# Output products directly behind the scores, dense pieces last, and denominators two steps later

### What is the reference?

```python
xn  = layernorm(x)
qkv = xn @ w_qkv                       # 16 heads of 64
q,k = rotary(q), rotary(k)             # half of the heads
s   = q k^T / 8 + decay + causal       # decay: -|i-j|/xi, half of the heads
att = (softmax(s) @ v) @ w_o
gate = softmax(xn @ gate_w.T)          # 8 experts
ffn = xn @ weight.T + 1/16 * sum_e gate_e * lora_V_e (lora_U_e xn)
y   = x + att * silu(ffn)
```

### What was edited?

In TensorE's program for two steps the two output products move from behind the dense pieces to a place ahead of them. In ScalarE's program `log_den` moves from step 1 of the next pair to step 3, `inverse_den` from step 3 (step 1 for c = 0) to step 5 (step 3). In VectorE's program `normalize` moves from step 4 to step 6 for c > 0 where ScalarE inverts. Nothing else is touched; the pairs that VectorE inverts keep their steps.

```diff
             if s + 2 < NSTEP:
                 scores(s + 2)
                 scores(s + 3)
+            attend(s)
+            attend(s + 1)
             while done < PIECES_BY[s + 1]:
                 next(fill)
                 done += 1
-            attend(s)
-            attend(s + 1)
...
-            if t == 1 and s > 1 and not reciprocal_on_dve(NPAIR * c + p - 1):
+            if t == 3 and s > 3 and not reciprocal_on_dve(NPAIR * c + p - 1):
                 log_den(NPAIR * c + p - 1)
-            if t == (3 if c else 1) and s > 3 and not reciprocal_on_dve(NPAIR * c + p - 1):
+            if t == (5 if c else 3) and s > 3 and not reciprocal_on_dve(NPAIR * c + p - 1):
                 inverse_den(NPAIR * c + p - 1)
...
-            if t == (NORM_T if reciprocal_on_dve(NPAIR * c + p - 1) else 4 if c else 3) and s > 3:
+            if t == (NORM_T if reciprocal_on_dve(NPAIR * c + p - 1) else 6 if c else 3) and s > 3:
                 normalize(NPAIR * c + p - 1)
```

### Where does the old version spend its time?

How to read it: one execution, slowest core, us unless ns; L and a number is a source line. 1 busy time by engine, 2 the same in 40 slices (tenths; PEclk the granted TensorE clock), 3 DMA queues, 4 the chain that set the end, 5 groups by cost and what they waited for, 6 DMA issues and landing times.

```text
span 644.3 us, 14693 instructions; the slowest of 8 cores (640.5 to 644.3 us)
## 1 busy us (share of the span) xinstructions
PE 566.7 (88%) x5152; PEld 264.8 (41%) x5152; DVE 359.1 (56%) x680; ACT 368.5 (57%) x458; POOL 68.6 (11%) x153
## 2 busy tenths in 40 slices
PE   1878888798989899989988998999999999997793
PEld 0444444344434344434443444444444444443341
DVE  6558689865665533253353226565665856564555
ACT  2222422345658667868777787665756766575440
POOL 3100100010000110001010000001000000000004
PEclk9998999989979999999999999999999999999897
DMA  8999702330101000005107011222222252110003
GB/s 178 163 215 182 174 18 50 70 95 2 33 12 24 17 2 2 1 2 99 34 3 134 2 34 38 70 69 68 73 82 68 77 208 87 50 36 6 0 3 131
DMA packets 27434, 42.01 MB, mean 65 GB/s; under 512 B 16722, under 2 KB 16850, under 8 KB 26852
## 3 DMA queue, kind: packets, MB, share of 16 engines
q1 hardware_dynamic: 24880, 29.63, 15.7%
q0 software_dynamic: 2016, 11.03, 10.4%
q10 hardware_dynamic: 468, 0.42, 0.2%
HBM read 40.03 MB, written 8.39 MB: 75 GB/s over the span
## 4 chain that ended last, share of the span: by engine, by line
PE 64%; DVE 14%; issue 11%; ACT 6%; DMA 2%; DVEq 1%; ACTq 0%; SPq 0%
PE psF L412 36%; PE psO L530 14%; PE psS L505 10%; ACT P L628 5%; PE psS L511 4%; DVE rot L720 2%; DVE rot L725 2%; DVE oc L807 2%; DVE oc L806 1%; DMA QO<-x 1%; PE psF L413 1%; DMA tgT<-tg 1%; DVE VA L699 1%; DVE wv L749 1%; DVE oc L812 1%
## 5 line engine op out<-in xcount | busy, mean ns | idle before, releaser
L628 ACT ACTIVATE P<-psS,biasc 128x1024 bf16<-128x1024 f32 (+1 forms) x320 | 298.6, 981 | 108.0 <-PE psS L505 54.4
L412 PE MATMUL psF<-xnT,wqk 128*64 128x512 bf16 x512 | 129.8, 396 | 7.3 <-DVE QO L721 2.5
L505 PE MATMUL psS<-QO,KT 64*128 64x512 bf16 (+3 forms) x640 | 105.7, 353 | 28.4 <-ACT P L628 26.4
L413 PE MATMUL psF<-xnT,wqk 128*64 128x512 bf16 x512 | 130.0, 396 | 0.0
L530 PE MATMUL psO<-P,VA 128*64 128x512 bf16 (+3 forms) x640 | 113.2, 352 | 1.1 <-DVE oc L806 1.1
L530 PE MATMUL psO<-P,ones 128*64 128x512 bf16 (+3 forms) x640 | 111.2, 352 | 0.6 <-DVE oc L807 0.6
L900 POOL TENSOR_SCALAR_AFFINE_SELECT P<-P 128x256 bf16<-128x256 bf16 x128 | 51.5, 412 | 536.3 <-ACT P L628 536.2
L412 PEld LDWEIGHTS psF<-xnT,wqk 128*64 128x64 bf16 x512 | 52.0, 113 | 67.3 <-issue 33.1
L505 PEld LDWEIGHTS psS<-QO,KT 64*128 64x128 bf16 x640 | 29.8, 93 | 105.8 <-issue 97.8
L412 PE MATMUL psF<-wqk,xnT 128*64 128x512 bf16 x256 | 65.5, 382 | 5.8 <-DVE wv L749 3.8
L412 PE MATMUL psF<-wqk,QO 128*64 128x512 bf16 x256 | 65.5, 392 | 3.7 <-DVE QO L824 2.7
(11 more groups left out here) (94 smaller groups left out, 668.0 us busy)
## 6 DMA issues: line engine op xcount, KB each, us to landing
wv<-x SPq DMA_DIRECT2D x12, 512.0 KB, 3.8
y<-wv SPq DMA_DIRECT2D x24, 256.0 KB, 2.1
QO<-x SPq DMA_DIRECT2D x8, 512.0 KB, 7.2
KT<-x SPq DMA_DIRECT2D x8, 512.0 KB, 6.8
wqk<-w_qk POOLq DMA_DIRECT2D x8, 512.0 KB, 23.5
wv<-w_v POOLq DMA_DIRECT2D x2, 1024.0 KB, 26.1
wqk<-w_ffT POOLq DMA_DIRECT2D x1, 2048.0 KB, 14.8
wqk<-w_o POOLq DMA_DIRECT2D x1, 2048.0 KB, 15.2
```

Source lines behind the costliest of these rows:

```text
L412: tensor.matmul(out[0:64, :], weights[:, 0:64], moving, start=start, stop=stop)
L413: return tensor.matmul(out[64:128, :], weights[:, 64:128], moving, start=start, stop=stop)
L505: mm = tensor.matmul(psS[:, lo + pre:lo + 512], KT[rows, kt:kt + 128], QO[rows, q + pre:q + 512], start=True, stop=not decay)
L628: scalar.activation(dst[:, :, pre:512], src[:, :, pre:512], AF.Exp, bias=biasc[:, 0:1], scale=0.125).then_inc(a_exp, 1)
```

### How long did it take before?

| | before |
|---|---|
| time, median of 3 runs | 644.77 us (643.95 to 685.53) |
| profiled execution, its own time | 645.85 us |
| span of its slowest core (core 5) | 644.3 us |
| span of the other cores | 640.5 to 644.2 us |
| TensorE matmul busy | 566.7 us (88%) |
| VectorE busy | 359.1 us (56%) |
| ScalarE busy | 368.5 us (57%) |
| GpSimd busy | 68.6 us (11%) |
| chain that ended last | TensorE 64%, VectorE 14%, issue 11%, ScalarE 6% |

### Did it help?

Change in run time: +8.2%.

The changed kernel is slower: 1.082 times the time of before (95% interval 1.0765 to 1.0873), 698.6 us in the profiled execution against 645.85 us. The median of its first four runs, 705.85 us, contains two in which one die ran at a lower clock, and the ratio leaves these out. The spans are 697.1 us (core 0) and 644.3 us (core 5 before): 52.8 us more.

A forecast was written before the change was run, and what follows sets the result against it. The prediction took TensorE, busy for 88% of the span, to bound the kernel. Its terms, 31 - 9 - 2.7 - 4, summed to about +15 us, giving 660 us with a range from 643 to 674.

The forecast's parts named there:

- The stall at each end of a pair in chunk 0: TensorE's wait for an eviction, normalize and a copy, partly covered by scores: 2 us for each of 8 ends.
- the forecast's own terms for a rotary unit: At pair ends: rotary eviction 2.4 us first to last operation, normalize 0.6, copy about 0.6, some 0.5 of scores as cover.
- The ends of chunk 1: TensorE's wait for an eviction and a copy at pair ends of chunk 1: 1.2 us each.
- 31 were forecast: New TensorE waits at the pair ends of all chunks, 5 us of them after chunk 1: 31 us added.
- 9 us for Exps: TensorE's waits for Exps, 26.4 us in all, shrink as ScalarE's Ln stops waiting for copies: 9 us given back.
- 2.7 us for the last normalize: TensorE's wait for the last normalize is covered by the final fill: 2.7 us given back.
- the credit of 4 us for eviction waits: VectorE catches up during the new stalls, sparing TensorE some 4 us of waits for evictions.

### Why was the prediction wrong?

The forecast was 660 us with a range to 674, slower by 15 us; the kernel became 53 us slower. The direction and the main mechanism held: **the copies out of `psO` queue on VectorE behind the evictions of the fill that now comes after the last output products, and TensorE waits for them where `psO` passes from one pair of heads to the next.** TensorE waited 41.2 us there, 1.7 before. With those copies moved ahead of the evictions (and in the first two chunks the `normalize` that has to precede them), and TensorE's order left as changed, the kernel took 652.4 us, 1.009 of before instead of 1.082. Three steps of the sum failed.

- *The stall at each end of a pair in chunk 0, put at 2 us (an eviction, `normalize` and a copy, less the scores).* It was 3.0 us on average: the waits at the eight ends add up to 24.3 us, not 16, with up to 5.2 us at one. At an end with 4.86 us VectorE was still on the unit before the last when the fill ended, so the rest of one rotary eviction, a whole one and `normalize` stood ahead of the copy. Even without that rest the forecast's own terms for a rotary unit (2.4, 0.6 and 0.6 us, less 0.5) add up to 3.1 us, and `normalize`, put at 0.6 us, holds the copy back 0.79 by the distance of the starts. The ends of chunk 1, put at 9.6 us, had 11.0. In all the waits grew by 39.5 us, where 31 were forecast.
- *A cost left out: the granted clock.* The sum has no term for it. After a stall of 4.86 us the matmuls ran at the lower level of TensorE's clock, 0.63 us instead of 0.38, for some 3 us. The mean clock of the profiled cores fell from 0.979 to 0.950: withheld are 0.021 x 644.3 = 13.5 us before and 0.050 x 697.1 = 34.9 us after, about 21 us more, and TensorE's busy time rose by 17.8 us for the same matmuls. That the stalls do this was shown in chunk 0 by filling six of them with useless score matmuls: the chunk went from a clock of 0.87 to 0.96, and the kernel from 698.6 to 688.7 us although it did 20.6 us more work. The Trainium skill, "TensorE: Matmul & The Clock Gate", section "HAM oscillation — how this bites in real kernels", describes matmuls that start at half the clock after each long wait; the trace agrees at this end, with 0.63 us against 0.38 behind the wait of 4.86 us.
- *The credits, 9 us for Exps and 2.7 us for the last normalize.* Neither came. The waits for Exps went from 26.4 to 27.8 us: chunk 1 gave back 5.6 us (6.8 to 1.2), and chunk 3 took 5.2 (1.1 to 6.3). The wait for the last `normalize` went from 2.7 to 2.5 us. The 9 us were a fair size for the later denominators alone, with which these waits fell from 26.4 to 17.5 us, but not with the products moved. Only the credit of 4 us for eviction waits came: in the rows of the projections' evictions they fell from 10.0 to 3.8 us.

By rows the balance is: 39.5 us more waits at `psO`, 1.4 for Exps, 17.8 more busy time, less 6.2 for evictions and 0.2 for `normalize`; 52.3 us of the 52.8. The clock is the largest part of what the forecast lacked.

The change has two parts, and they don't add. The later denominators alone took 630.5 us, 2.4% faster than before, because ScalarE waits 18.8 us for the copies where it waited 66.2, and the Exps behind those waits come earlier. The products' move alone took 696.3 us, as slow as both together. The gain has no place there: in chunk 1, where most of it came from, TensorE waits 1.2 us for Exps and 12.5 us for the copies, with the products' move alone as with both parts. With the copies ahead of the evictions later denominators gave nothing either: 1.0093 of before with and 1.0097 without them.

Of the 10.9 us by which chunk 3 grew some 9 are read from waits: 3.9 at `psO` and 5.2 for Exps. The Exps were held by ScalarE's other work, which in ScalarE's order waits for dense pieces that now come after the products. ScalarE's waits in chunk 3 before, for the gates' softmax (first row) and the silu:

```profile
ACT gu L587 <- DVE gu L744: 17.6, 15, 2.3
ACT rot L597 <- DVE wv L749: 4.3, 7, 1.0
```

and in the changed kernel:

```profile
ACT gu L587 <- DVE gu L744: 30.3, 14, 4.9
...
ACT rot L597 <- DVE wv L749: 12.5, 12, 1.9
```

With the copies ahead of the evictions, where no wait at `psO` is left in chunk 3, TensorE still waits 6.1 us for Exps there and these two waits are 26.4 and 12.6 us; with the later denominators alone they are 1.1, 18.2 and 4.4. So they come with the products' place. That the one causes the other is argued from rows; no run moved this work alone. The kernel with the copies ahead still stands 22 us above the one with the later denominators alone (652.4 and 630.5 us): 10.7 us of it in chunk 0, where its clock is 0.91 against 0.95, 5.2 in chunk 1, 3.0 in chunk 2, 4.8 in chunk 3. These stretches run from copy to copy, and its copies stand earlier in the program, so the bounds shift by some 4 us. What share of that belongs to the products' place and what to the evictions being later is open.

### What carries over to other kernels?

When a TensorE block moves, ask for each buffer it fills what the emptying engine has in its own program between the trigger and the copy: the copy keeps its old place in that queue, and now waits for work that used to come before it. Count the backlog, not one operation, and read it from the busiest stage. And price a stall of some microseconds on TensorE twice, as idle time and as slow matmuls behind it; and time the parts of a change apart, since here one part alone gained 2.4% where both together lost 8%.

### What did the runs show of the hardware that was not expected?

TensorE can be made faster by giving it more to do: 192 useless matmuls in six waits took 9.9 us off the kernel. Not every slow stretch begins right behind the wait: in the changed kernel, after a wait of 3.00 us, the first product took 0.41 us, and the dense pieces that followed 0.63 us for more than 3 us:

```profile
114.82 0.41 PE L530 MATMUL psO<-P,VA 128*64 128x512 bf16 x2 [3.00 <-DVE oc L806]
...
116.34 0.63 PE L412 MATMUL psF<-xnT,wqk 128*64 128x512 bf16 x1
...
119.59 0.38 PE L412 MATMUL psF<-xnT,wqk 128*64 128x512 bf16 x1
```
